# A vision-transformer tower on eight cores: the stage order of the last feed-forward stages taken from stage 6 of 12 on

## The chip, the cores and the metric

The kernel runs as one launch on the eight cores of a Trainium2 chip. Each core works on 16 of the 128 images, with the same program and the same weights, and nothing is exchanged between the cores. The metric is the device time in microseconds (us) of the slowest core.

The engines of a core take their instructions in the order in which the program lists them, and meet only at semaphores: TensorE (PE; its weight loads are listed as PEld), VectorE (DVE), ScalarE (ACT), GpSimd (POOL), and SyncE (SP), which issues the loads and stores here.

## The reference, cut to what matters

An image becomes 196 patch tokens and one class token of 256 values. A residual attention block with 16 heads follows, then a residual feed-forward block, to which the change belongs:

```python
gf = global_net(x.mean(axis=1, keepdims=True))      # three small layers, one value per image
out = x                                             # x: the layer-normed tokens
for _ in range(3):                                  # three cycles
    h = gelu(out @ w1 + b1)                         # 256 -> 256
    h = gelu(h @ w2 + b2)                           # 256 -> 128
    h = gelu(h @ w3 + b3)                           # 128 -> 64
    tf = sigmoid(h @ w4 + b4)                       # 64 -> 1 value per token
    coupling = 0.1 + adaptive_range * (0.7 * gf + 0.3 * tf - 0.5) * 2.0
    out = out + coupling * twist(out)               # twist swaps and negates quarters
```

## The kernel before, in words

**The algebra.** The twist is linear, so every cycle's first layer is a combination of two products that are made once: A = x W1 and B = twist(x) W1. Per token, the input of the first gelu in cycle 1 is A + kappa B, where kappa is the coupling of cycle 0. In cycle 2 it is A times one per-token factor plus B times another. The kernel calls A the "a" part and B the "b" part; both stand in the buffer `AB`.

**Tiling.** The 16 images form two blocks of eight (`i` = 0 and 1). In a block, four pairs of images, `c` = 0 to 3, of 394 tokens each, form two groups: G = 0 (pairs 0 and 1) and G = 1 (pairs 2 and 3). `e` says which pair of the group is meant. A stage is one (i, cycle, G), and `STAGES` lists twelve of them, numbered from 0: 0 to 5 are the first block, 6 to 11 the second (6 is cycle 0 of group 0, 7 is cycle 0 of group 1, 8 is cycle 1 of group 0, and so on).

**What a stage does.** `layer2` (TensorE, one per pair; input from `gelu1`), `gelu2` (ScalarE), `layer3` (TensorE, L1756), `gelu3` (ScalarE, L788), `layer4` (TensorE, L1766), `tanh` (ScalarE, L797), `kappas` (VectorE, L1181). Then, except in the last cycle, `replicate` (TensorE, L1775) spreads the per-token values over 128 rows for one pair at a time, and `preactivation` (VectorE, L1229 and L1232 after cycle 0) makes the input of `gelu1` (ScalarE, L775) for that pair, two stages further on. After stages of cycle 2 VectorE and GpSimd write the finished images: `finish` (VectorE, L1260 and L1262).

**The order by hand.** No planner is at work: each engine's block of the program writes its order out in loops over the stages. Up to stage `SHORT` - 1 one loop body is used, and from `SHORT` on another. The first-layer work of the second block is spread over the stages of the first block and the first two of the second:

```python
LATER = {1: ((("x", 0),), (("x", 1),)), 2: ((("x", 2),), (("x", 3),)), 3: ((("a", 0),), (("a", 1),)),
         4: ((("a", 2),), (("a", 3),)), 5: ((("g", 0),), (("b", 0),)), 6: ((("b", 1),), (("b", 2),)),
         7: ((("b", 3),), ())}
SHORT = 8
```

An entry gives the `fill` and the `end` of a stage. An item ("b", c) is, on TensorE, `layer1_all(1, "b", c)`: twelve matmuls (L1732) into banks 6 and 7; and on ScalarE `keep(1, "b", c)`: one copy (L591) of the two banks to `AB`. TensorE starts an item only when ScalarE's copy of the item before has freed the banks.

**The two bodies on TensorE.** The first one: `layer3`, the fill, `layer2` of the next stage for pair 0, `layer4`, `layer2` for pair 1, `replicate` for both pairs, the end. The second one: `layer3`, `replicate` of the stage before for pair 1, `layer4`, both `layer2` of the next stage, `replicate` of this stage for pair 0. So in the second one a stage's second replicate stands in the next stage, behind its `layer3`.

**VectorE.** Its order is not touched: `stage(j)` for all j, and behind stage 6 `finish(0, 1, e)` for both e, 16 instructions that write images of the first block. `preactivation` waits for the replicate of its pair (`rep_done`).

Of the kernel before, what the change touches and what calls it, by code (L numbers as in the profile page):

```python
# [46 lines left out]
def build(nc, a, slots, out):  # L47

    B, _, KT, NP = a["x"].shape
    T = NP + 1  # L50
    TS = [P, T - P]
# [10 lines left out]
    with ctx:  # L62
# [243 lines left out]
        def four(name):  # L306
# [25 lines left out]
        LATER = {1: ((("x", 0),), (("x", 1),)), 2: ((("x", 2),), (("x", 3),)), 3: ((("a", 0),), (("a", 1),)),  # L332
                 4: ((("a", 2),), (("a", 3),)), 5: ((("g", 0),), (("b", 0),)), 6: ((("b", 1),), (("b", 2),)),
                 7: ((("b", 3),), ())}

        SHORT = 8
        TB0 = ((2, 1, 0), (3, 4, 5))

        def TB(cyc, G):

            b = TB0[G]
            return (b[2], b[0], b[1]) if cyc == 2 else b
# [244 lines left out]
        def _(act):  # L587
# [178 lines left out]
            def gelu1(i, cyc, G, e):  # L766

                c = 2 * G + e
                if cyc == 0:
                    act.wait_ge(ab_ready[c], 2 * i + 1)  # L770
                    act.wait_ge(l2_done[c], i * CYCLES)
                for mt in range(2):
                    if cyc:
                        act.wait_ge(z_ready[c], i * 4 + (cyc - 1) * 2 + mt + 1)
                    s.activation(a1[:, c, mt, :], a1[:, c, mt, :] if cyc else AB[:, c, 0, mt, :], ACT.Gelu,  # L775
                                 bias=cn_b1[:, mt:mt + 1]).then_inc(a1_ready[c], 1)

            def gelu2(i, cyc, G, e):

                c = 2 * G + e  # L780
                act.wait_ge(l2_done[c], i * CYCLES + cyc + 1)
                s.activation(a2[:, c, :], ps[:, TB(cyc, G)[e], 0:N2], ACT.Gelu, bias=cn_b2[:, 0:1])\
                 .then_inc(a2_ready[c], 1)

            def gelu3(i, cyc, G):

                act.wait_ge(l3_done[G], i * CYCLES + cyc + 1)
                s.activation(a3[:, G, :], ps[:, TB(cyc, G)[2], 0:N2], ACT.Gelu, bias=cn_b3[:, 0:1])\  # L788
                 .then_inc(a3_ready[G], 1)

            def tanh(i, cyc, G):

                n = i * CYCLES + cyc
                act.wait_ge(l4_done[G], n + 1)
                if n:
                    act.wait_ge(kap_ready[G], n)
                s.activation(th[:, G, :], ps[:, TB(cyc, G)[0], 0:8], ACT.Tanh, bias=cn_b4[:, 1:2], scale=0.5)\  # L797
                 .then_inc(th_ready[G], 1)

            def later(items):  # L800

                for kind, c in items:
                    if kind == "x":
                        x_copy(1, c)
                    elif kind == "a":
                        keep(1, "a", c)
                    elif kind == "b":
                        keep(1, "b", c)
                    else:
                        for l in range(3):  # L810
                            gnet(1, l)
# [23 lines left out]
            gelu2(0, 0, 1, 1)  # L835
            for j in range(1, SHORT):
                fill, end = LATER.get(j, ((), ()))
# [12 lines left out]
                    gelu2(*STAGES[j + 1], 1)  # L850
                later(end)
            for j in range(SHORT, len(STAGES)):
                gelu3(*STAGES[j])
                if j + 1 < len(STAGES):
                    gelu1(*STAGES[j + 1], 0)
                tanh(*STAGES[j])
                if j + 1 < len(STAGES):
                    gelu1(*STAGES[j + 1], 1)
                    gelu2(*STAGES[j + 1], 0)
                    gelu2(*STAGES[j + 1], 1)  # L860
            act.wait_ge(fin_ready[1], 6 * QUADS)
            for t in range(2):
                for n in range(2):
# [452 lines left out]
        def _(pe):  # L1316
# [425 lines left out]
            def layer2(i, cyc, G, e):  # L1742

                c = 2 * G + e
                n = i * CYCLES + cyc
                for f in range(2):
                    pe.wait_ge(a1_ready[c], n * 2 + f + 1)
                    mm = t_.matmul(ps[:, TB(cyc, G)[e], 0:N2], cn_w2[:, f, :], a1[:, c, f, :], start=f == 0,  # L1748
                                   stop=f == 1)
                mm.then_inc(l2_done[c], 1)  # L1750

            def layer3(i, cyc, G):

                for e in range(2):
                    pe.wait_ge(a2_ready[2 * G + e], i * CYCLES + cyc + 1)
                    mm = t_.matmul(ps[e * F3:e * F3 + F3, TB(cyc, G)[2], 0:N2], cn_w3[:], a2[:, 2 * G + e, :],  # L1756
                                   start=True, stop=True, tile_position=(0, e * F3))
                mm.then_inc(l3_done[G], 1)

            def layer4(i, cyc, G):  # L1760

                pe.wait_ge(a3_ready[G], i * CYCLES + cyc + 1)
                for k in range(4):
                    n, t = divmod(k, 2)
                    at = n * T + t * P
                    mm = t_.matmul(ps[:TS[t], TB(cyc, G)[0], 2 * k:2 * k + 2], a3[:, G, at:at + TS[t]], cn_w4e[:],  # L1766
                                   start=True, stop=True)
                mm.then_inc(l4_done[G], 1)

            def spread(b, per_token, c):  # L1770

                for k in range(4):
                    n, t = divmod(k, 2)
                    at, M = n * T + t * P, TS[t]
                    mm = t_.transpose(ps[:, b, at:at + M], per_token[:M, 2 * k + c % 2:2 * k + c % 2 + 1]  # L1775
                                      .to_broadcast([M, P]), ident[:M, :M])
                mm.then_inc(rep_done[c], 1)

            def replicate(i, cyc, G, e):

                b, c = TB0[G], 2 * G + e
                if cyc == 0:
                    pe.wait_ge(kap_ready[G], i * CYCLES + 1)
                    spread(b[1 + e], kap[:, G, 0, :], c)
                elif cyc == 1:
                    pe.wait_ge(rs2_ready[G], 2 * i + 2)
                    spread((b[1], b[0])[e], rs2[:, G, 0, :], c)
                    if e:
                        pe.wait_ge(scaled[2 * G], 4 * i + 3)
                    spread((b[2], b[1])[e], rs2[:, G, 1, :], c)  # L1790
# [3 lines left out]
            def later(items):  # L1794

                for kind, c in items:
                    pe.wait_ge(last[0], last[1])
                    if kind == "x":
                        for f in range(FT):
                            x_transpose(1, c, f)  # L1800
                        last[:] = xh_done[c], 3
                    elif kind == "g":
                        gnet(1, 0)
                        last[:] = g_ready, 6
                    else:
                        layer1_all(1, kind, c)
                        last[:] = ab_ready[c], 3 + "ab".index(kind)
# [39 lines left out]
            layer2(0, 0, 1, 1)  # L1847
            for j in range(1, SHORT):
                fill, end = LATER.get(j, ((), ()))
# [12 lines left out]
                replicate(*STAGES[j], 1)  # L1862
                later(end)
            for j in range(SHORT, len(STAGES)):
                layer3(*STAGES[j])
                if j > SHORT:
                    replicate(*STAGES[j - 1], 1)
                layer4(*STAGES[j])
                if j + 1 < len(STAGES):
                    layer2(*STAGES[j + 1], 0)  # L1870
                    layer2(*STAGES[j + 1], 1)
                    replicate(*STAGES[j], 0)


# [75 lines left out]
```

## Time and profile before

| | us |
|---|---|
| median of 3 runs (lowest, highest) | 475.48 (474.52, 476.33) |
| the profiled execution, its own time | 476.42 |
| its span on the slowest core, number 5 (spans of the eight: 470.0 to 474.7) | 474.7 |
| between time and span | 1.72 |
| stage 6 begins on TensorE (`layer3`) | 420.92 |
| last gelu1 of the second block's cycle 1 ends (stage 9, pair 1) | 442.87 |

Engine shares of the span: TensorE matmul 91%, VectorE 77%, TensorE weight loads 73%, ScalarE 65%, GpSimd 53%. All times below are counted from the start of the span of core 5. In a timeline line the first number is the start and the second the time from start to end; "x4" means that four instructions are merged. A matmul of `layer2` or `layer3` in float32 leaves two records, so `layer2` of one pair (two matmuls) is "x4", and `layer3` of both pairs is "x4". `layer4` is "x8", and a replicate of cycle 0 is "x4" for a pair.

### The profile page before, as it was taken

What the parts mean: (1) busy time and instruction counts of PE and PEld (TensorE: products, weight loads), DVE (VectorE), ACT (ScalarE), POOL (GpSimd) and SP (SyncE); (2) the same over time, 40 slices, a digit from 0 to 9 for tenths busy, and PEclk for the clock granted to TensorE, in tenths of its full rate; (3) what the DMA queues carried; (4) which work ended last, traced back from release to release, by engine and by line L of the source; (5) the groups of instructions that cost most, each with busy time, mean ns of one, the idle gap of its engine ahead of it and who ended that gap; (6) DMA issues with size and microseconds to landing.
All of it is one profiled execution on the core that took longest, in us unless ns stands there. A gap on an engine that the chain in (4) does not pass through costs nothing.

```text
span 474.7 us, 11092 instructions; the slowest of 8 cores (470.0 to 474.7 us)
## 1 busy us (share of the span) xinstructions
PE 432.9 (91%) x3956; PEld 348.8 (73%) x3956; DVE 363.7 (77%) x920; ACT 309.4 (65%) x748; POOL 251.1 (53%) x393
## 2 busy tenths in 40 slices
PE   5998899999999999999999997989799989899770
PEld 3978689788798897887988875767688657677440
DVE  7586967888788788797887989696775488358887
ACT  1055678777787787777777876955655665755641
POOL 9136383865946848659558678464481000350024
PEclk9998999999999999999999899999689999999996
DMA  7433462444424624433324225234000000022004
GB/s 202 156 102 80 111 143 68 122 100 113 122 63 116 149 53 122 106 105 70 70 63 100 61 57 115 54 74 104 2 2 1 1 0 1 0 70 68 1 0 137
DMA packets 27294, 36.63 MB, mean 77 GB/s; under 512 B 2456, under 2 KB 22760, under 8 KB 27240
## 3 DMA queue, kind: packets, MB, share of 16 engines
q1 hardware_dynamic: 27240, 35.93, 30.3%
q8 instruction: 32, 0.52, 0.5%
q14 instruction: 22, 0.18, 0.1%
HBM read 11.13 MB, written 3.23 MB: 30 GB/s over the span
## 4 chain that ended last, share of the span: by engine, by line
PE 73%; DVE 12%; ACT 8%; issue 3%; POOL 2%; DMA 1%; SPq 0%; DVEq 0%; POOLq 0%; ACTq 0%
PE ps L1322 14%; PE ps L1732 8%; PE ps L1373 6%; PE ps L1412 6%; PE ps L1360 6%; PE ps L1748 5%; PE ps L1397 5%; PE ps L1476 3%; PE ps L1457 3%; PE ps L1459 3%; PE ps L1466 2%; PE ps L1421 2%; DVE mx L1009 2%; PE ps L1401 1%; PE ps L1333 1%
## 5 line engine op out<-in xcount | busy, mean ns | idle before, releaser
L1322 PE MATMUL ps<-xb,w_tok 128*128 128x196 f32 x384 | 85.2, 356 | 0.1
L1009 DVE TENSOR_REDUCE mx<-ps 69x2 f32<-69x396 f32 x128 | 65.0, 556 | 10.8 <-PE ps L1466 10.8
L583 POOL TENSOR_SCALAR h<-h,fin 128x256 f32<-128x256 f32 (+1 forms) x28 | 19.6, 712 | 88.1 <-DVE fin L1214 88.1
L1322 PEld LDWEIGHTS ps<-xb,w_tok 128*128 128x128 f32 x384 | 65.8, 201 | 0.4 <-issue 0.3
L499 POOL TENSOR_TENSOR qkv<-qkv,early 128x256 f32<-128x256 f32 (+1 forms) x32 | 23.3, 729 | 78.6 <-DVE qkv L968 78.6
L598 ACT ACTIVATE p<-ps 128x394 f32<-128x394 f32 x128 | 57.6, 512 | 6.0 <-PE ps L1373 5.2
L485 POOL TENSOR_SCALAR_AFFINE_SELECT p<-p 128x512 f32<-128x512 f32 x64 | 43.9, 687 | 27.0 <-ACT p L598 26.6
L1002 DVE TENSOR_REDUCE mx<-ps 128x4 f32<-128x512 f32 x64 | 42.3, 681 | 18.1 <-PE ps L1459 17.9
L1373 PE MATMUL ps<-qZ,kT 128*128 128x396 f32 (+1 forms) x256 | 49.0, 326 | 4.3 <-ACT qT L591 1.4
L1373 PEld LDWEIGHTS ps<-qZ,kT 128*128 128x128 f32 (+1 forms) x256 | 39.0, 173 | 9.6 <-issue 3.5
L1748 PE MATMUL ps<-a,feed 128*128 128x394 f32 x96 | 37.6, 512 | 5.2 <-ACT a L775 5.0
L591 ACT ACTIVATE qkv<-ps 128x512 f32<-128x512 f32 (+1 forms) x64 | 37.8, 590 | 0.0
L617 ACT ACTIVATE sq<-ps 128x256 f32<-128x256 f32 (+1 forms) x64 | 24.2, 377 | 18.3 <-PE ps L1360 18.3
L591 ACT ACTIVATE hnT<-ps 128x256 f32<-128x256 f32 (+1 forms) x32 | 10.6, 335 | 38.7 <-PE ps L1350 38.7
L591 ACT ACTIVATE kT<-ps 128x396 fp32r<-128x396 f32 x64 | 29.9, 495 | 8.6 <-PE ps L1412 8.6
L591 ACT ACTIVATE qT<-ps 128x396 fp32r<-128x396 f32 x64 | 28.4, 502 | 10.5 <-PE ps L1412 10.4
L1360 PE MATMUL ps<-w_heads,hnT 64*128 64x256 f32 (+1 forms) x256 | 34.1, 384 | 1.1 <-ACT hnT L591 1.1
L1457 PE MATMUL ps<-kZ,qT 128*128 128x256 f32 x128 | 30.5, 332 | 0.9 <-DVE mx L1002 0.9
L1397 PE MATMUL ps<-p,qkv 128*17 128x197 f32 x512 | 30.6, 331 | 0.7 <-DVE mx L1009 0.6
L1412 PE MATMUL ps<-ident_r,k 128*128 128x128 f32 (+1 forms) x256 | 29.8, 252 | 1.4 <-POOL k L507 1.4
L501 POOL TENSOR_TENSOR qkv<-qkv 128x256 f32<-128x256 f32 (+1 forms) x32 | 29.6, 926 | 2.5
L979 DVE CAST k<-qkv 128x512 fp32r<-128x512 f32 (+1 forms) x32 | 23.7, 741 | 8.8 <-POOL qkv L501 8.8
(197 smaller groups left out, 1112.3 us busy)
## 6 DMA issues: line engine op xcount, KB each, us to landing
qZ<-qT SPq DMA_DIRECT2D x32, 396.0 KB, 4.8
xb<-in_x SPq DMA_DIRECT2D x15, 588.0 KB, 6.5
kZ<-kT SPq DMA_DIRECT2D x64, 128.0 KB, 2.6
out<-h SPq DMA_DIRECT2D x8, 256.0 KB
qZ<-mxT SPq DMA_DIRECT2D x64, 3.1 KB
out<-h SPq DMA_DIRECT2D x8, 128.0 KB
w_tok<-in_w_tok SPq DMA_DIRECT2D x3, 256.0 KB, 5.1
xb<-in_x SPq DMA_DIRECT2D x3, 196.0 KB, 6.4
```

Of the source, the lines that this page charges most:

```text
L485: g.affine_select(out=v, in_=v, compare_op=ALU.is_ge, fill=0.0, base=0, pattern=[[0, HG], [1, P]], channel_multiplier=-1).then_inc(m_done, 1)
L591: return s.activation(o, i_, ACT.Copy)
L598: s.activation(p0[:, i, 2 * jj:2 * jj + 2, :], ps[:, (b0, b1)[jj], 0:2 * TE].rearrange("p (a b) -> p a b", b=TE)[:, :, 0:T], ACT.Exp).then ...
L1002: v.tensor_reduce(mx[:, 0, 4 * i:4 * i + 4], ps[:, SBANK[3 * i], :].rearrange("p (a b) -> p a b", b=P), AX.X, ALU.max, negate=True).then_i ...
L1009: v.tensor_reduce(mx[:T1, 1, 4 * i + c:4 * i + 4:2], ps[:T1, SBANK[3 * i + 1 + c], 0:2 * TE].rearrange("p (a b) -> p a b", b=TE), AX.X, AL ...
L1322: mm = t_.matmul(ps[:, W[ft], 0:NP], w_tok[:, k, ft * P:ft * P + P], xb[:, m % XB, k, :], start=k == 0, stop=k == KT - 1)
L1360: mm = t_.matmul(bank[:, f], hnT[rows, f, t * P:t * P + M], w_heads[rows].rearrange("p s h d -> p s (h d)"), start=True, stop=True)
L1373: mm = t_.matmul(ps[:M, b, x_ * 2 * N:x_ * 2 * N + 2 * N].rearrange("p (a b) -> p a b", b=N), kT[:, par, j, keys], qZ[:, :, j, queries], s ...
L1397: t_.matmul(ps[SLOT * i:SLOT * i + HD + 1, W[jj], j2 * T:j2 * T + T], qkv[:, r, 0, V, 4 * j + i, :], p0[:, j, i, :], start=True, stop=Fals ...
L1412: mm = t_.transpose(ps[:, banks[b], j2 * TE + t * P:j2 * TE + t * P + M].bitcast(F32R), x2[:M, t, h:h + 2, :, :].rearrange("p h s d -> p ( ...
L1457: t_.matmul(ps[:, b, x_ * 2 * P:x_ * 2 * P + 2 * P].rearrange("p (a b) -> p a b", b=P), qT[:, j, 0:P], kZ[:, :, j, :], start=x_ == 0, stop ...
L1748: mm = t_.matmul(ps[:, TB(cyc, G)[e], 0:N2], cn_w2[:, f, :], a1[:, c, f, :], start=f == 0, stop=f == 1)
```

## The change

`SHORT` goes from 8 to 6, so stages 6 and 7 are issued in the order of the second loop body on TensorE and ScalarE. That body had no place for `LATER` items, since none were left from stage 8 on, and now gets two: the fill stands behind `layer4` (TensorE) and behind `gelu1` of pair 1 (ScalarE), and the end stands last.

```diff
-        SHORT = 8
+        SHORT = 6
@@ ScalarE
             for j in range(SHORT, len(STAGES)):
+                fill, end = LATER.get(j, ((), ()))
                 gelu3(*STAGES[j])
                 if j + 1 < len(STAGES):
                     gelu1(*STAGES[j + 1], 0)
                 tanh(*STAGES[j])
                 if j + 1 < len(STAGES):
                     gelu1(*STAGES[j + 1], 1)
+                    later(fill)
                     gelu2(*STAGES[j + 1], 0)
                     gelu2(*STAGES[j + 1], 1)
+                later(end)
@@ TensorE
             for j in range(SHORT, len(STAGES)):
+                fill, end = LATER.get(j, ((), ()))
                 layer3(*STAGES[j])
                 if j > SHORT:
                     replicate(*STAGES[j - 1], 1)
                 layer4(*STAGES[j])
+                later(fill)
                 if j + 1 < len(STAGES):
                     layer2(*STAGES[j + 1], 0)
                     layer2(*STAGES[j + 1], 1)
                     replicate(*STAGES[j], 0)
+                later(end)
```

No instruction is added or removed. VectorE, GpSimd and SyncE keep their programs.

## Rows read from the trace of the kernel before

**Rows 1.** The page's head.

```profile
span 474.7 us, 11092 instructions; the slowest of 8 cores (470.0 to 474.7 us)
```

**Rows 2.** Busy time by stretch: length, engines (instructions), TensorE clock, DMA share, GB/s.

```profile
421.80:430.60 8.80, 8.70 (x51) 7.24 (x52) 6.36 (x18) 4.76 (x10) 4.75 (x6) 1.00 0.31 92
...
450.00:460.00 10.00, 7.88 (x41) 4.63 (x42) 7.33 (x21) 5.37 (x11) 0.63 (x2) 1.00 0.00 0
460.00:475.00 15.00, 2.41 (x12) 1.08 (x12) 11.57 (x40) 3.54 (x7) 8.11 (x11) 0.71 0.37 108
```

**Rows 3.** The chain that ended last: start, length, engine and line.

```profile
387.33 0.14 DVE rs L1191
...
387.51 0.57 PE ps L1775 x4
...
388.18 0.98 DVE AB L1235
...
442.23 0.64 ACT a L775
...
443.84 0.36 PE ps L1775 x4
```

**Rows 4.** TensorE's timeline, stages 6 and 8 to 9.

```profile
421.91 0.45 PE L1732 MATMUL ps<-x_high,wt_high 128*128 128x394 f32 x1
...
424.19 1.49 PE L1748 MATMUL ps<-a,feed 128*128 128x394 f32 x4
425.51 0.75 PE L1766 MATMUL ps<-cn_w4e,a 128*128 128x2 f32 x8
426.12 1.57 PE L1748 MATMUL ps<-a,feed 128*128 128x394 f32 x4
427.54 0.85 PE L1775 MATMUL ps<-ident,kap 128*128 128x128 f32 x8
428.19 0.42 PE L1732 MATMUL ps<-x_high,wt_high 128*128 128x394 f32 x1
...
430.54 0.88 PE L1756 MATMUL ps<-a,feed 128*64 128x394 f32 x4
...
439.55 0.86 PE L1766 MATMUL ps<-cn_w4e,a 128*128 128x2 f32 x8 [0.68 <-ACT a L788]
440.27 3.57 PE L1748 MATMUL ps<-a,feed 128*128 128x394 f32 x8
...
444.46 0.93 PE L1756 MATMUL ps<-a,feed 128*64 128x394 f32 x4
445.33 0.91 PE L1775 MATMUL ps<-ident,rs 128*128 128x128 f32 x8
```

**Rows 5.** ScalarE's timeline: gelu3 of stages 6 and 8.

```profile
421.85 0.60 ACT L788 ACTIVATE a<-ps,feed 128x394 f32<-128x394 f32 x1
...
438.91 0.59 ACT L788 ACTIVATE a<-ps,feed 128x394 f32<-128x394 f32 x1 [0.97 <-PE ps L1756]
```

**Rows 6.** VectorE's timeline, stages 6 to 8.

```profile
425.09 0.49 DVE L1172 TENSOR_SCALAR alpha<-gth,c_gf 128x8 f32<-128x8 f32 x2
426.91 0.23 DVE L1181 SCALAR_TENSOR_TENSOR kap<-th,c_tf,alpha 128x8 f32<-128x8 f32 x1 [1.33 <-ACT th L797]
428.18 0.57 DVE L1229 TENSOR_TENSOR a<-AB,ps 128x394 f32<-128x394 f32 x1 [1.04 <-PE ps L1775]
...
430.35 0.56 DVE L1229 TENSOR_TENSOR a<-AB,ps 128x394 f32<-128x394 f32 x1
...
432.50 0.35 DVE L1260 SCALAR_TENSOR_TENSOR h<-hn,fin,h 128x128 f32<-128x128 f32 x1
...
436.70 0.22 DVE L1181 SCALAR_TENSOR_TENSOR kap<-th,c_tf,alpha 128x8 f32<-128x8 f32 x1
437.79 0.57 DVE L1229 TENSOR_TENSOR a<-AB,ps 128x394 f32<-128x394 f32 x1 [0.87 <-PE ps L1775]
...
442.12 0.22 DVE L1181 SCALAR_TENSOR_TENSOR kap<-th,c_tf,alpha 128x8 f32<-128x8 f32 x1
```

## The prediction, made before the changed kernel ran

> **What bounds the kernel now, and where the change acts.** I read the page first: the slowest core's span is 474.7 us [rows 1]. The change touches only the stages from 6 on, so I looked for the stretch in which its two stages lie and asked who sets the pace there and after it. The busy times by stretch show TensorE with 8.70 of 8.80 us at full clock from 421.80 to 430.60, and VectorE with 6.36 [rows 2]; by that, TensorE is the bound in stage 6. The timelines tell how this hands over. TensorE runs from 421.91 to the end of stage 7 with next to no gap [rows 4]. VectorE gets kappa of stage 6 at 426.91, waits for the replicate until 428.18, and from there has work without a gap until 436.70: the preactivations of pairs 0 and 1 (to 430.35 and 432.50), then the sixteen finish instructions (to 436.70) [rows 6]. Kappa of stage 7 stands behind them in VectorE's order, so it starts when VectorE is free and not when its tanh is ready. Then come a replicate, and the two preactivations of stage 7, from 437.79 to 442.12 [rows 6].
>
> The chain of waits says what follows: gelu1 of stage 9's pair 1 starts at 442.23, as soon as the last of these preactivations is there, and its layer2 is followed by the replicate of stage 8 at 443.84 [rows 3]. From stage 8 on both kernels list the same instructions in the same order, except that the second replicate of stage 7 may come a little later. So the end of the kernel follows the time at which VectorE finishes the preactivations of stage 7, now 442.12. The question is only where that point goes.
>
> **The change, part by part.** No instruction is added and none removed, so nothing is to be priced but places in the queues.
>
> TensorE, stage 6. Now the twelve matmuls of ("b", 1) start at 421.91, in the time in which gelu3 runs on ScalarE. After the change layer4 stands ahead of them, and it needs gelu3. Gelu3 starts at 421.85 [rows 5]. In stage 8, where layer4 waits for gelu3 in just this way, gelu3 starts at 438.91 and layer4 at 439.55, 0.64 later [rows 5, 4]. So layer4 starts at 421.85 + 0.64 = 422.49, and a gap of 0.6 us opens on an engine that has none now. The rest is a sum of start-to-start distances on TensorE, all from [rows 4]:
>
> - layer4 to what is behind it: 440.27 - 439.55 = 0.72. ("b", 1) starts at 423.21.
> - ("b", 1) to layer2: 424.19 - 421.91 = 2.28. Layer2 of pair 0 starts at 425.49.
> - two layer2: 425.51 - 424.19 = 1.32 and 427.54 - 426.12 = 1.42. Replicate of pair 0 starts at 428.23.
> - one replicate, half of 428.19 - 427.54 = 0.65: 0.33. ("b", 2), the end of stage 6, starts at 428.56.
> - ("b", 2) to layer3 of stage 7: 430.54 - 428.19 = 2.35. Layer3 starts at 430.91.
> - layer3 to the replicate behind it: 445.33 - 444.46 = 0.87. Replicate of pair 1 starts at 431.78.
>
> VectorE, stage 6. It starts a preactivation 428.18 - 427.54 = 0.64 after the replicate does [rows 6, 4]. Pair 0 starts at 428.23 + 0.64 = 428.87, 0.7 later than now, and takes 430.35 - 428.18 = 2.17, to 431.04. Pair 1 then has to wait for its replicate until 431.78 + 0.64 = 432.42. Now it starts at 430.35. It is **2.07 us late**. Queued behind it on VectorE are the finish instructions and kappa of stage 7. What the new order gives in exchange is an earlier kappa of stage 6: layer4 now starts 425.51 - 422.49 = 3.0 us earlier, and VectorE is held until 425.58 by the alphas [rows 6], so kappa can come 1.3 us before 426.91. This is worth nothing, since the replicate that uses it is behind ("b", 1) and two layer2 on TensorE.
>
> VectorE to stage 7. Pair 1 takes 432.50 - 430.35 = 2.15 and the finish instructions 436.70 - 432.50 = 4.20, so kappa of stage 7 starts at 432.42 + 6.35 = 438.77 instead of 436.70. Nothing else competes there: the replicate of stage 7 is by then the only thing TensorE waits for. By the same distances TensorE reaches it earlier: layer4 of stage 7 waits for gelu3, which stands behind the copy of ("b", 2) on ScalarE, and can start at about 432.5; 0.72 + 2.28 + 1.32 + 1.42 more bring TensorE to the replicate at 438.2, while kappa is ready after 439.0. What a waited-for replicate costs is seen in stage 2: VectorE's last small operation ends at 387.33 + 0.14 = 387.47, the replicate starts at 387.51, and VectorE uses it at 388.18 [rows 3], 0.71 after the end. Kappa itself takes 0.22 [rows 6], and with 0.03 for its hand-over VectorE starts 0.96 after kappa's start. Now the distance is 437.79 - 436.70 = 1.09 [rows 6], because layer2 held TensorE. This gives back 0.13. The preactivations of stage 7 thus start at 439.73 and end 442.12 - 437.79 = 4.33 later [rows 6], at 444.06. The second replicate of stage 7 is now behind layer3 of stage 8, at 439.7 + 0.3 + 0.87, well before 441.9, when VectorE asks for it.
>
> Sum: 444.06 - 442.12 = +1.94 us, that is 2.07 - 0.13. ScalarE's moves cost nothing: its copy of ("b", 1) follows at once on matmuls that end near 425.5, and gelu2 of stage 7's pair 1, near 429.1, is covered by ("b", 2) on TensorE until 430.91. If that cover were gone, layer3 would wait for it, but it would then also stand 1.8 us earlier. GpSimd waits for nothing of stages 6 or 7. SyncE's stores move with the finish instructions, and its last ones wait for images that are finished only behind stage 11.
>
> **How sure each term is.** The gap of 0.6 us could be zero only if layer4 needed nothing from gelu3, which it does. ("b", 2) ahead of layer3 has 2.35 from its own row. The one place where I use a row from another setting is the 0.87 and the 0.33; a replicate in float32 could cost 0.33 to 0.65. With all small errors I bound the sum by +1.5 (no gap at all ahead of layer4, everything else as it is) and +2.5 (each of the six distances 0.1 longer).
>
> A rule for reading TensorE weighs against this. The Trainium skill ("Perfetto Trace Analysis", Identifying the Most-Contended Engine) says that matmul busy time is a poor measure of TensorE's headroom and that the share of LDWEIGHTS is a better one. By it the stretch would have 1.56 of 8.80 us to spare (7.24 of weight loads), the delay would be absorbed there and the sum would be about 0; by the start-to-start distances nothing is spare, and it is +1.94. I go by the distances, since the twelve matmuls follow each other without a gap.
>
> **Rivals.**
>
> *Absorbed.* TensorE has room in stage 6 and the second replicate comes in time. For it: weight loads fill only 7.24 of 8.80 us [rows 2]. Against: replicate of pair 1 would have to start at 430.35 - 0.64 = 429.71, and 2.35 of ("b", 2) plus 0.87 lie between the first replicate and it. Change 0, time 475.5.
>
> *Faster.* The earlier kappa of stage 6 counts. It would if TensorE could take up the replicate when kappa is ready, at about 425.8, in place of 427.54. Then VectorE would start up to 1.3 us sooner and all behind it too: 475.5 - 1.3 = 474.2. It decides from the point where the first replicate starts before 427.54 and the second before 429.71. Against it: the order on TensorE puts 2.28 + 1.32 + 1.42 us of matmuls between layer4 and the replicate.
>
> *TensorE's clock falls.* There are new pauses: 0.6 and 0.4 us ahead of two layer4, and about 0.9 us ahead of the replicate of stage 7. Where it was busy for 7.88 of 10 us the granted clock was 1.00, and in the last 15 us, with 2.41 busy, it was 0.71 [rows 2]. If it fell to the lower level (1.2 of 2.4 GHz) after stage 7, matmuls would take up to twice their time; on the chain, TensorE lies between gelu1's end at 442.23 + 0.64 = 442.87 and the end of the replicate at 443.84 + 0.36 = 444.20 [rows 3], 1.3 us, and if each of the four stages from 8 on has as much: 4 x 1.3 = +5.3, time 480.8. The busy share after the change stays near that of 450 to 460, so I hold this for unlikely.
>
> *Late by more.* Other waits appear (the copy of ("b", 3) ahead of gelu2 of stage 8, the new place of the second replicate of stage 7): +2.5 to +4, time 478 to 479.5.
>
> **How the numbers follow.** The profiled execution took 476.42 us for a span of 474.7, and the median of the runs shown is 475.48, 0.94 less. The span becomes 476.6, that execution's time 478.4, and the median 475.48 + 1.94 = 477.4, 0.41% more. Half a per cent, about what a measurement of this kernel can tell from no change, is 2.38 us, and the sum lies just inside it. Chances: the forecast 0.76, absorbed 0.08, faster 0.05, clock 0.03, late by more 0.08. The runs before differ by 1.8 us among themselves, so a true +1.94 would be measured above +2.38 about one time in four: slower 0.2 + 0.03 + 0.08 = 0.31; faster 0.05 and a little for chance, 0.07; the same 0.62. Absorbed, faster and clock make 0.16; leaving out these, with the spread of the runs on both sides of 1.5 to 2.5, gives 475.8 to 478.9.
>
> **What would show it.** In the changed profile: layer4 of stage 6 ahead of the twelve matmuls, about 0.6 us behind gelu3's start, with a gap before it; VectorE idle about 1.4 us ahead of the second pair's preactivation of stage 6, released by L1775; kappa of stage 7 starts 438.77 - 428.87 = 9.9 us after the first preactivation of stage 6, against 436.70 - 428.18 = 8.5 now; from the start of gelu3 of stage 6 to kappa of stage 8, 22.2 us against 20.3 now. The prediction is wrong if the idle time of VectorE in stage 6 is near nil, if kappa of stage 7 is not held by the finish instructions, or if the stages after 8 are not those of before.

## The result, and the profile after

| | before | changed |
|---|---|---|
| median, us (runs) | 476.33 (15) | 477.93 (15) |
| ratio of the times, 95% interval | 1 | 1.0048 (1.0028 to 1.0069) |
| the profiled execution, and its span | 476.42, 474.7 | 480.79, 479.1 |

By the ratio the kernel became slower by 0.48%, or 2.3 us of 476.33 (1.3 to 3.3). That is clear of zero, and just inside the half per cent; the forecast was +0.41%, 1.94 us. The medians in the table differ by less, 1.60 us; in one run of the changed kernel, 513.91 us, one die was in a slower state with a lower granted clock, and the ratio leaves it out. The forecast time, 477.4, was counted from the median of the first three runs before (475.48); over fifteen runs that median is 476.33, and the changed kernel's is 477.93.

The two profiled spans are 4.4 us apart, and most of that is not the change. The first rows of the changed kernel, from ScalarE's and TensorE's timelines of its slowest core (number 2; the lines of TensorE and VectorE stand three further down than before), show where stage 6 begins:

```profile
424.34 0.59 ACT L788 ACTIVATE a<-ps,feed 128x394 f32<-128x394 f32 x1
```

Gelu3 of stage 6 starts at 424.34, against 421.85 before [rows 5]: 2.49 us of the 4.4 have gone by ahead of the first instruction that the change touches. So all that follows is counted from this start, and one distance serves as the marker, **D: from the start of gelu3 of stage 6 to the start of kappa of stage 8**. Before it is 442.12 - 421.85 = 20.27 us.

```profile
424.98 0.86 PE L1769 MATMUL ps<-cn_w4e,a 128*128 128x2 f32 x8 [0.69 <-ACT a L788]
425.70 0.42 PE L1735 MATMUL ps<-x_high,wt_high 128*128 128x394 f32 x1
...
427.95 2.81 PE L1751 MATMUL ps<-a,feed 128*128 128x394 f32 x8
430.60 0.51 PE L1778 MATMUL ps<-ident,kap 128*128 128x128 f32 x4
430.91 0.42 PE L1735 MATMUL ps<-x_high,wt_high 128*128 128x394 f32 x1
...
433.26 0.88 PE L1759 MATMUL ps<-a,feed 128*64 128x394 f32 x4
434.07 0.56 PE L1778 MATMUL ps<-ident,kap 128*128 128x128 f32 x4
...
437.82 2.81 PE L1751 MATMUL ps<-a,feed 128*128 128x394 f32 x8
441.38 0.56 PE L1778 MATMUL ps<-ident,kap 128*128 128x128 f32 x4 [0.74 <-DVE kap L1184]
```

These rows answer to [rows 4]. Layer4 stands first, 0.64 us behind gelu3's start, with 0.69 us of TensorE idle ahead of it (released by L788). Both layer2 are now one entry of eight. The one replicate of eight before is now two of four, and between them lie ("b", 2) and layer3.

VectorE's timeline, which answers to [rows 6]:

```profile
428.18 0.34 DVE L1184 SCALAR_TENSOR_TENSOR kap<-th,c_tf,alpha 128x8 f32<-128x8 f32 x1
431.25 0.57 DVE L1232 TENSOR_TENSOR a<-AB,ps 128x394 f32<-128x394 f32 x1 [2.73 <-PE ps L1778]
...
434.74 0.57 DVE L1232 TENSOR_TENSOR a<-AB,ps 128x394 f32<-128x394 f32 x1 [1.25 <-PE ps L1778]
...
441.11 0.21 DVE L1184 SCALAR_TENSOR_TENSOR kap<-th,c_tf,alpha 128x8 f32<-128x8 f32 x1
442.07 0.56 DVE L1232 TENSOR_TENSOR a<-AB,ps 128x394 f32<-128x394 f32 x1 [0.75 <-PE ps L1778]
...
446.39 0.22 DVE L1184 SCALAR_TENSOR_TENSOR kap<-th,c_tf,alpha 128x8 f32<-128x8 f32 x1
```

Kappa of stage 6 does come early, 3.84 us after gelu3 (before 5.06), and then VectorE waits 2.73 us for the first replicate. It waits another 1.25 us, new in this kernel, for the second. D = 446.39 - 424.34 = **22.05, 1.78 us more than before**. Over all eight cores it is 22.05 to 22.07 in the changed kernel and 20.26 to 20.27 in the kernel before, although gelu3 of stage 6 starts anywhere from 416.69 to 424.34 in the changed one. From kappa of stage 8 on next to nothing has changed: to kappa of stage 11 it takes 21.30 us, and 21.31 before, and from there to the end of the span 11.41, and 11.27 before. So the 4.4 us between the spans are 2.49 + 1.78 - 0.01 + 0.14.

### The profile page after: what moved, and what is told of

It reads as the page before. It is cut to its first block, busy times and chain, and to the rows that moved or that the text cites. A ratio compares the mean times of both kernels' runs of the same rounds, so it can differ in the third digit from the quotient of the medians.

```text
span 479.1 us, 11092 instructions; the slowest of 8 cores (471.3 to 479.1 us)
## 1 busy us (share of the span) xinstructions
PE 436.6 (91%) x3956; PEld 350.1 (73%) x3956; DVE 360.5 (75%) x920; ACT 309.6 (65%) x748; POOL 251.3 (52%) x393
## 4 chain that ended last, share of the span: by engine, by line
PE 70%; DVE 12%; ACT 8%; issue 3%; POOL 3%; DMA 2%; SPq 1%; DVEq 0%; POOLq 0%; ACTq 0%
PE ps L1325 14%; PE ps L1735 8%; PE ps L1363 6%; PE ps L1415 6%; PE ps L1376 5%; PE ps L1400 5%; PE ps L1751 5%; PE ps L1479 3%; PE ps L1460 3%; PE ps L1462 2%; PE ps L1469 2%; PE ps L1424 2%; PE ps L1404 2%; DVE mx L1012 2%; PE ps L1336 1%
## 5 line engine op out<-in xcount | busy, mean ns | idle before, releaser
L1376 PEld LDWEIGHTS ps<-qZ,kT 128*128 128x128 f32 (+1 forms) x256 | 37.8, 167 | 9.9 <-issue 3.5
L1363 PE MATMUL ps<-w_heads,hnT 64*128 64x256 f32 (+1 forms) x256 | 35.3, 389 | 2.5 <-issue 1.4
L1400 PE MATMUL ps<-p,qkv 128*17 128x197 f32 x512 | 31.9, 341 | 1.0 <-POOL p L489 0.9
L489 POOL TENSOR_SCALAR_AFFINE_SELECT p<-p 69x276 f32<-69x276 f32 x64 | 30.4, 475 | 0.0
```

What stands on the lines that cost most here:

```text
L1363: mm = t_.matmul(bank[:, f], hnT[rows, f, t * P:t * P + M], w_heads[rows].rearrange("p s h d -> p s (h d)"), start=True, stop=True)
L1376: mm = t_.matmul(ps[:M, b, x_ * 2 * N:x_ * 2 * N + 2 * N].rearrange("p (a b) -> p a b", b=N), kT[:, par, j, keys], qZ[:, :, j, queries], s ...
L1400: t_.matmul(ps[SLOT * i:SLOT * i + HD + 1, W[jj], j2 * T:j2 * T + T], qkv[:, r, 0, V, 4 * j + i, :], p0[:, j, i, :], start=True, stop=Fals ...
```

## The experiments

All runs are compared by D, since it is free of what happens in the first 420 us, and by the ratio to runs of the kernel before on the same chip. My theory, called the queue theory below: the loss is made of a gap ahead of layer4 and of the second replicate's place behind ("b", 2).

**1. Both replicates ahead of ("b", 2).** TensorE, in the changed kernel:

```diff
-                if j > SHORT:
+                if j > SHORT + 1:
                     replicate(*STAGES[j - 1], 1)
...
                     replicate(*STAGES[j], 0)
+                if j == SHORT:
+                    replicate(*STAGES[j], 1)
                 later(end)
```

> The changed kernel, but in stage 6 both replicates stand ahead of ("b", 2), as in the kernel before; layer4 still stands ahead of ("b", 1). Marker for all runs: D, from the start of gelu3 of stage 6 to the start of kappa of stage 8 (before 442.12 - 421.85 = 20.27 us; changed kernel 446.39 - 424.34 = 22.05 us). Queue theory (the loss is the place of the second replicate plus the gap ahead of layer4): VectorE no longer waits 1.25 us for the second pair, kappa of stage 7 comes about 15.4 us after the marker's start, and then TensorE is the later one, reaching the replicate of stage 7 at about 16.4; D = 21.4, about +1.1 us against before. Rival (the gap ahead of layer4 makes the whole loss, and the second replicate is hidden behind the finish instructions): D stays 22.05.

D = 441.87 - 420.42 = 21.45; ratio 1.0034 (1.0015 to 1.0052). The rival is out: with the second replicate back, 0.6 us return. ScalarE's, TensorE's and VectorE's rows of this run show which engine is now late:

```profile
420.42 0.59 ACT L788 ACTIVATE a<-ps,feed 128x394 f32<-128x394 f32 x1
```

```profile
434.25 2.81 PE L1751 MATMUL ps<-a,feed 128*128 128x394 f32 x8
436.90 0.51 PE L1778 MATMUL ps<-ident,kap 128*128 128x128 f32 x4
```

```profile
435.86 0.22 DVE L1184 SCALAR_TENSOR_TENSOR kap<-th,c_tf,alpha 128x8 f32<-128x8 f32 x1
437.55 0.57 DVE L1232 TENSOR_TENSOR a<-AB,ps 128x394 f32<-128x394 f32 x1 [1.47 <-PE ps L1778]
```

Kappa of stage 7 is there from 15.4 us on, but TensorE is in its two layer2 until 16.48. In the changed kernel it was the other way round: its replicate of stage 7 had 0.74 us of idle time ahead of it, released by kappa.

**2. First-layer work ahead of layer4 again, on TensorE only.**

```diff
                     replicate(*STAGES[j - 1], 1)
+                if j == SHORT:
+                    later(fill)
+                    layer2(*STAGES[j + 1], 0)
                 layer4(*STAGES[j])
-                later(fill)
-                if j + 1 < len(STAGES):
-                    layer2(*STAGES[j + 1], 0)
+                if j > SHORT:
+                    later(fill)
+                if SHORT < j < len(STAGES) - 1:
+                    layer2(*STAGES[j + 1], 0)
+                if j + 1 < len(STAGES):
                     layer2(*STAGES[j + 1], 1)
```

> The changed kernel, but in stage 6 ("b", 1) and the first layer2 stand ahead of layer4 again on TensorE, as in the kernel before; the second replicate keeps its new place behind ("b", 2) and layer3. Queue theory: no gap ahead of layer4, first replicate at the old distance (about 5.7 us after gelu3 of stage 6 starts), the second at about 9.2, kappa of stage 7 at about 16.2, D = 21.5, about +1.2 us against before (20.27). Rival (gap ahead of layer4 makes the whole loss): D back at 20.3.

D = 447.81 - 425.31 = 22.50; ratio 1.0058 (1.0032 to 1.0083). Both expectations missed. ScalarE's and TensorE's timelines show why:

```profile
429.76 0.27 ACT L797 ACTIVATE th<-ps,feed 128x8 f32<-128x8 f32 x1 [2.83 <-PE ps L1769]
429.92 1.13 ACT L775 ACTIVATE a<-AB,feed 128x394 f32<-128x394 f32 x2
```

```profile
430.59 1.59 PE L1751 MATMUL ps<-a,feed 128*128 128x394 f32 x4 [0.87 <-ACT a L775]
```

ScalarE still had the tanh ahead of gelu1 of stage 7's pair 1. With layer4 late again, the tanh held that gelu1 until 429.92, though its input, a part of `AB`, waits for nothing of stage 6, and TensorE's layer2 started at 430.59 with 0.87 us of idle time, 5.28 us after gelu3. I had overlooked that the two engines' orders belong together.

**3. The same with ScalarE's order put back too.** Its first loop runs over stage 6 as well:

```diff
-            for j in range(1, SHORT):
+            for j in range(1, SHORT + 1):
...
-            for j in range(SHORT, len(STAGES)):
+            for j in range(SHORT + 1, len(STAGES)):
```

> The earlier run with ("b", 1) ahead of layer4 gave D = 22.50 and not 21.5: layer2 of stage 7's pair 1 started 1.0 us late, 5.28 us after gelu3, because ScalarE had the tanh (which waits for the now later layer4) ahead of gelu1 of that pair. Here ScalarE too has stage 6 in the old order, so the only difference from the kernel before in stage 6 is that the second replicate stands behind ("b", 2) and layer3 of stage 7. If that reading is right: layer2 of pair 1 at 4.3, first preactivation at 6.3 as before, second at 9.9 instead of 8.5, D = 21.5 (+1.2 on before). Rival (something else delays that layer2): D stays at 22.5.

D = 442.63 - 421.18 = 21.45; ratio 1.0014 (0.9991 to 1.0036). The first preactivation starts at the old distance of 6.3 us, the second at 9.8. VectorE's rows, and TensorE's replicate of stage 7:

```profile
427.49 0.57 DVE L1232 TENSOR_TENSOR a<-AB,ps 128x394 f32<-128x394 f32 x1 [1.04 <-PE ps L1778]
...
430.98 0.56 DVE L1232 TENSOR_TENSOR a<-AB,ps 128x394 f32<-128x394 f32 x1 [1.24 <-PE ps L1778]
```

```profile
437.61 0.56 PE L1778 MATMUL ps<-ident,kap 128*128 128x128 f32 x4 [0.76 <-DVE kap L1184]
```

So without the gap the second replicate's place makes D 1.18 us longer, and the 1.24 us wait ahead of it is the mechanism. Stage 7 keeps the new order here, but it is hidden: its replicate had been waiting 0.76 us for kappa. The two parts can be read in kappa of stage 7. It starts 14.85 us after gelu3 of stage 6 in the kernel before, 15.44 with the gap alone (run 1), 16.16 with the late replicate alone (this run) and 16.77 with both: 0.59 + 1.31 = 1.90 of the 1.92.

**4. Only stage 7 in the new order** (`SHORT = 7`).

> SHORT = 7: only stage 7 is issued in the new order, stage 6 as in the kernel before. My prediction took stage 7's new order as free because kappa of stage 7 was later than TensorE. Here kappa is at its old distance (14.85 us after gelu3 of stage 6 starts), but layer4 of stage 7 has to wait for gelu3 behind the copy of ("b", 2), and ("b", 3) and both layer2 come behind it, so TensorE reaches the replicate at about 15.9 in place of 15.3: D = 20.9, +0.6 us. Rival (stage 7's order costs nothing, all of the loss is stage 6): D = 20.1 to 20.3.

D = 440.42 - 419.59 = 20.83, +0.56 us; ratio 1.0008 (0.9986 to 1.0031), which alone could not tell it from nothing. TensorE's and VectorE's rows:

```profile
429.83 0.86 PE L1769 MATMUL ps<-cn_w4e,a 128*128 128x2 f32 x8 [0.69 <-ACT a L788]
...
432.81 2.81 PE L1751 MATMUL ps<-a,feed 128*128 128x394 f32 x8
435.46 0.51 PE L1778 MATMUL ps<-ident,kap 128*128 128x128 f32 x4
```

```profile
434.43 0.22 DVE L1184 SCALAR_TENSOR_TENSOR kap<-th,c_tf,alpha 128x8 f32<-128x8 f32 x1
436.10 0.57 DVE L1232 TENSOR_TENSOR a<-AB,ps 128x394 f32<-128x394 f32 x1 [1.45 <-PE ps L1778]
```

Kappa stands at its old distance, 14.84, and the replicate starts at 15.87 in place of 437.15 - 421.85 = 15.30. Stage 7's new order is not free. It costs 0.56 us when kappa of stage 7 is on time, through a new wait of 0.69 us ahead of layer4 of stage 7, and was invisible in the changed kernel because kappa was later still.

**5. The finish instructions moved behind stage 8** (VectorE: `if j == 8` for `if j == 6`).

> The changed kernel with VectorE's sixteen finish instructions (first block, group 1) moved from behind stage 6 to behind stage 8. Queue theory: kappa of stage 7 is no longer held by them and comes at about 12.6 us instead of 16.8, 4.2 us earlier; but TensorE reaches the replicate only at 16.1, so D falls by about 0.95 only, to 21.1. The finish instructions then hold kappa of stage 9, which costs about 3.2 there, so the kernel is some 2 us slower than the changed one. Rival (VectorE alone sets the pace in stages 6 and 7): D falls by 4.2 to 17.9.

D = 441.09 - 420.00 = 21.09. The kernel was timed once, 479.22 us, beside a median of 476.25 before on the same chip; one time does not settle by how much it is slower, and the distances have to say it. TensorE and VectorE:

```profile
433.47 2.81 PE L1751 MATMUL ps<-a,feed 128*128 128x394 f32 x8
436.12 0.51 PE L1778 MATMUL ps<-ident,kap 128*128 128x128 f32 x4
```

```profile
432.57 0.22 DVE L1184 SCALAR_TENSOR_TENSOR kap<-th,c_tf,alpha 128x8 f32<-128x8 f32 x1
436.77 0.57 DVE L1232 TENSOR_TENSOR a<-AB,ps 128x394 f32<-128x394 f32 x1 [3.98 <-PE ps L1778]
```

Kappa came 4.2 us earlier and VectorE then sat idle for 3.98 us, because TensorE's order reaches the replicate at 16.12, not before. The later price was larger than I expected: kappa of stage 8 to kappa of stage 11 took 25.43 us, 4.1 more than the 21.3 of the others, not 3.2.

**6. Both replicates right behind ("b", 1)**, so that the early kappa is used at once.

```diff
                 later(fill)
+                if j == SHORT:
+                    for e in range(2):
+                        replicate(*STAGES[j], e)
                 if j + 1 < len(STAGES):
                     layer2(*STAGES[j + 1], 0)
                     layer2(*STAGES[j + 1], 1)
-                    replicate(*STAGES[j], 0)
+                    if j > SHORT:
+                        replicate(*STAGES[j], 0)
```

Replicate of the stage before, pair 1, is again taken up from `j > SHORT + 1` only.

> The changed kernel, but in stage 6 both replicates stand right behind ("b", 1), ahead of both layer2, so that the early kappa of stage 6 is used. VectorE starts stage 6 at about 4.9 us after gelu3 (before 6.3), kappa of stage 7 comes at 13.4 (before 14.85). Queue theory: TensorE then is the one that is late, since layer3 of stage 7 and with it layer4, ("b", 3) and both layer2 of stage 8 come 1 us later than in the changed kernel; the replicate of stage 7 starts near 17.1 and D = 22.1, 1.8 us worse than before in spite of the early start. Rival (the early kappa is worth its time): D = 18.9.

D = 442.31 - 420.21 = 22.10; ratio 1.0034 (1.0006 to 1.0063). VectorE:

```profile
425.13 0.57 DVE L1232 TENSOR_TENSOR a<-AB,ps 128x394 f32<-128x394 f32 x1 [0.75 <-PE ps L1778]
...
433.66 0.22 DVE L1184 SCALAR_TENSOR_TENSOR kap<-th,c_tf,alpha 128x8 f32<-128x8 f32 x1
437.99 0.56 DVE L1232 TENSOR_TENSOR a<-AB,ps 128x394 f32<-128x394 f32 x1 [4.11 <-PE ps L1778]
```

VectorE starts stage 6 at 4.92, 1.4 us sooner than before, and loses all of it and more in one wait of 4.11 us.

**Eight kernels, one sum.** The start of the replicate of stage 7 is the later of two times, both counted from gelu3 of stage 6: kappa's start plus 0.27, and the time at which TensorE's order reaches it. D is that start plus 5.0 (4.96 to 5.02 in all eight rows).

| kernel | kappa + 0.27 | replicate starts | late is | D |
|---|---|---|---|---|
| before | 15.12 | 15.30 | TensorE | 20.27 |
| 4: stage 7 only | 15.11 | 15.87 | TensorE | 20.83 |
| 5: finish later | 12.84 | 16.12 | TensorE | 21.09 |
| 1: both replicates early | 15.71 | 16.48 | TensorE | 21.45 |
| 3: only the second replicate late | 16.43 | 16.43 | kappa | 21.45 |
| changed | 17.04 | 17.04 | kappa | 22.05 |
| 6: replicates behind ("b", 1) | 13.72 | 17.13 | TensorE | 22.10 |
| 2: ScalarE's order against TensorE's | 17.49 | 17.49 | kappa | 22.50 |

In the kappa rows TensorE has idled 0.74 to 0.76 us ahead of the replicate, released by kappa. In the TensorE rows it comes from other matmuls without a gap; there the start is read off and not derived, and the test is that the expectations of runs 1, 4, 5 and 6 had named it within 0.1 us. What made TensorE late in those four runs is mostly idle time further ahead, where it waited for gelu3 or kappa: 0.69 us in run 4, 0.89 in run 5, 1.38 in run 1 and 1.83 in run 6, for a replicate that starts 0.57, 0.82, 1.18 and 1.83 us later than before. The kernel before has next to no idle time between gelu3 of stage 6 and that replicate: its first-layer matmuls stand just where TensorE would wait.

**7. A faster kernel.** The same reading points at stages 8 and 9 of the kernel before. There VectorE waits 3.3 us in two waits (1.55 and 1.73, L1235 for L1775), and each time the replicate stands behind layer2 of pair 1, which waits for gelu1. TensorE's second body of the kernel before, with `SHORT` = 8:

```diff
                 layer3(*STAGES[j])
-                if j > SHORT:
-                    replicate(*STAGES[j - 1], 1)
                 layer4(*STAGES[j])
                 if j + 1 < len(STAGES):
                     layer2(*STAGES[j + 1], 0)
-                    layer2(*STAGES[j + 1], 1)
                     replicate(*STAGES[j], 0)
+                    layer2(*STAGES[j + 1], 1)
+                    replicate(*STAGES[j], 1)
```

> The kernel before (SHORT = 8) with another second body on TensorE from stage 8 on: layer3, layer4, layer2 of pair 0, replicate of pair 0, layer2 of pair 1, replicate of pair 1. D (gelu3 of stage 6 to kappa of stage 8) stays 20.3. Second marker, E: from kappa of stage 8 to kappa of stage 11, 21.31 us before (463.43 - 442.12) and 21.30 after. If VectorE sets the pace in stages 8 and 9 and only waits because layer2 of pair 1 stands ahead of the replicate, the preactivation starts 1.36 us after kappa in place of 2.17 (stage 8) and 2.36 (stage 9): E = 19.5, 1.8 us less, ratio about 0.996. Rival (the later layer2 of pair 1 delays the next tanh and hence kappa): E stays near 21.3.

D = 20.26, E = 19.46; median 473.92 us, ratio **0.9947 (0.9927 to 0.9967)**. That is 2.5 us less (1.6 to 3.5), where D and E together show 1.86. It is the fastest by median and by distance, though run 8's ratio does not differ from it beyond the intervals. VectorE's kappas of stages 8 and 11, and its waits between them:

```profile
440.47 0.22 DVE L1181 SCALAR_TENSOR_TENSOR kap<-th,c_tf,alpha 128x8 f32<-128x8 f32 x1
...
459.93 0.35 DVE L1181 SCALAR_TENSOR_TENSOR kap<-th,c_tf,alpha 128x8 f32<-128x8 f32 x1
```

```profile
DVE AB L1235 <- PE ps L1775: 1.4, 2, 0.7
```

The row for the same stretch of the kernel before is:

```profile
DVE AB L1235 <- PE ps L1775: 3.3, 2, 1.7
```

**8. The same body from stage 6 on**, that is, the changed kernel with it.

> The changed kernel (SHORT = 6) with the same new second body, so that it holds from stage 6 on, with ("b", 1) behind layer4 and ("b", 2) at the stage's end as in the changed kernel. Queue theory: the first replicate of stage 6 starts about 4.9 us after gelu3 and the second about 1.7 later, ahead of ("b", 2); VectorE starts stage 6 at 5.6 (before 6.3, changed kernel 6.9) and is not stopped; the replicate of stage 7 starts at about 15.2 behind one layer2 only; D = 20.15, E = 19.5, 1.9 us less than before, ratio about 0.996. Rival (placing first-layer work behind layer4 costs by itself, wherever the replicates stand): D = 21 or more.

D = 20.50, E = 19.65, 40.15 together, against 39.72 in run 7, 41.58 before and 43.35 changed; ratio 0.9955 (0.9932 to 0.9977). With the new body `SHORT` = 6 costs 0.43 us and no longer 1.77. What remains, I had missed: D was expected at 20.15 and E at 19.5. The replicate of stage 7 now starts at 15.19, but layer2 of stage 8's pair 1 is behind it, so the tanh of stage 8 is late, and the late stage also makes VectorE wait 0.91 us for its next replicate, 0.72 in run 7. VectorE's row shows the first of these waits:

```profile
441.53 0.23 DVE L1184 SCALAR_TENSOR_TENSOR kap<-th,c_tf,alpha 128x8 f32<-128x8 f32 x1 [0.26 <-ACT th L797]
```

## Why the prediction was right, and where a step of it missed

**The end follows the preactivations of stage 7.** Right: from kappa of stage 8 to kappa of stage 11 it takes 21.30 us in place of 21.31.

**The gap ahead of layer4.** Right: 0.64 us from gelu3's start, as taken from stage 8.

**The sum along TensorE.** The second preactivation of stage 6 starts 434.74 - 424.34 = 10.40 us after gelu3, before 8.50: 1.90 us late, where the sum had 2.07 (and a wait of about 1.4 us, which is 1.25). Of the terms, two layer2 took 2.65 for 2.74, layer3 0.81 for 0.87, the twelve matmuls 2.25 for 2.28 and one replicate 0.31 for 0.33. Each of these was a little shorter than its row, and one hand-over (0.67 for 0.64) longer. All the difference of the sum, 1.78 for 1.94, is in these.

**Kappa of stage 7 held behind the finish instructions.** Right in the changed kernel: 6.37 us later for 6.35, and the replicate waited 0.74 us for kappa. The give-back of 0.13 is measured as 0.96 for 1.09 from kappa to VectorE.

**Stage 7's own order costed at nothing.** In the changed kernel it is indeed hidden, TensorE reaching the replicate at 437.82 + 2.65 - 424.34 = 16.13 (foreseen at about 16.35) and kappa at 16.77. But I named only the hiding and not the price behind it, which run 4 gives: 0.56 us. So "Nothing else competes there" held here because kappa was 0.9 us later than TensorE (0.8 foreseen), and is no property of the new order. Run 1 shows when the price falls due. Taking away the 1.25 us wait won 0.60, since TensorE was next.

**The lower bound.** I wrote +1.5 for "no gap at all ahead of layer4". By my own terms that case is 2.07 - 0.6 - 0.13 = 1.3, and run 3, which is that case, measured 1.18. The bound was too narrow; the measured kernel has the gap.

**The rivals.** Absorbed is out: the new wait of 1.25 us is on the path. Faster is out, and more than its size was wrong: I let all that follows move with an early kappa, while run 6 used the kappa 1.4 us early and D still came out 1.83 us above the one before, because TensorE then waits three times where it did not before: 0.69 us for gelu3 of stage 6, 0.45 for kappa and 0.69 for gelu3 of stage 7, which make the 1.83. *Late by more* is out, as nothing was added behind kappa of stage 7. The clock rival is out as well. The busy times by stretch of the changed kernel (length, engines, granted clock, DMA) show the full clock in the stretches with the new gaps and behind them, and a lower mean (0.73) only at the end, as before (0.71):

```profile
424.30:433.10 8.80, 8.12 (x44) 6.83 (x44) 5.90 (x17) 4.88 (x10) 4.74 (x6) 1.00 0.31 92
433.10:441.40 8.30, 7.36 (x39) 4.91 (x37) 6.91 (x22) 5.84 (x10) 0.00 (x0) 1.00 0.18 55
441.40:446.40 5.00, 4.65 (x25) 2.48 (x26) 4.19 (x9) 2.51 (x5) 0.00 (x0) 1.00 0.24 70
...
454.00:464.00 10.00, 7.61 (x40) 4.55 (x40) 7.60 (x21) 5.62 (x11) 0.36 (x1) 1.00 0.00 0
464.00:479.00 15.00, 2.68 (x13) 1.15 (x12) 11.61 (x40) 3.52 (x7) 8.40 (x12) 0.73 0.37 108
```

**The rule weighed against the distances.** In run 5 VectorE had kappa ready for almost 4 us and TensorE would not take it up. In that stretch matmuls fill 4.30 of 4.30 us and weight loads 2.94:

```profile
432.50:436.80 4.30, 4.30 (x20) 2.94 (x19) 0.33 (x3) 2.52 (x4) 0.00 (x0) 1.00 0.00 0
```

The Trainium skill ("Perfetto Trace Analysis", Identifying the Most-Contended Engine) judges TensorE's headroom by measures such as the share of weight loads, and not by matmul busy time. As an estimate by that share, 1.36 us would be free there. The trace disagrees for this question: what counted was the order, and the start-to-start distances gave the change in D to 0.2 us.

The ratio (2.3 us, interval 1.3 to 3.3), the medians (1.60 us) and the trace (1.78 us) agree within the interval; the timed runs do not show whether there is more than the 1.78.

## What to carry to other kernels

When two engines feed each other in a fixed order, write down for each hand-over the two times that compete, and take the later; the second one is the price of the next repair. In this kernel it paid to put an instruction that another engine waits for ahead of bulk work that nobody waits for (run 1), and ahead of work that itself has to wait (run 7). It did not pay where the instruction had to wait too: bulk work that is ready belongs into that wait (the gap ahead of layer4, and run 6). Where the order is changed on one engine, go through the partner's order too: run 2 lost 1.05 us to a tanh in the wrong place.

## What was not expected of the hardware

The distances repeat far better than the spans. Between the cores of one execution the start of stage 6 moved by over 7 us (416.69 to 424.34), yet D moved by 0.02 us over the eight cores, and runs 4, 5 and 6 met their forecasts of 20.9, 21.1 and 22.1 within 0.1. A change of 1.8 us in 476 can thus be read off one profile where fifteen timed runs of each kernel leave an interval 2 us wide. This holds for the part that the distance spans, and not for the 420 us ahead of it.
